# Low part of layer 1's transposed attention rows: made by GpSimd from a ScalarE copy, with the output product's high parts first

### Which function is being tuned?

```python
# q: layer-normed x, k = v = context; B = 8 blocks of 128 tokens, 32 heads of 16, 8 key groups
scores = jnp.einsum('bghnd,bgsd->bghns', query, key) / D_HEAD ** 0.5
scores = jnp.where(mask, scores, jnp.finfo(scores.dtype).min)
attention = jax.nn.softmax(scores, axis=-1)
out = jnp.einsum('bghns,bgsd->bghnd', attention, value)
out = out.transpose(0, 3, 1, 2, 4).reshape(b, n, D_MODEL)
return out @ w_out.T        # x = x + tanh(g) * this
```

### Which lines change?

For blocks 0 to 6, ScalarE follows its high copy with a second copy of the same transposed rows from PSUM into `hrow`, as plain float32. GpSimd then subtracts the high part from that copy, after its two `shift1` of an odd step, where before VectorE subtracted it from PSUM at the head of the next step. Block 7 stays with VectorE. In `rows_out` the eight matmuls that have the high part of the rows as weights come first and wait for the high part and the second copy; the four with the low part come after and wait for the low part. In the old code the three products of each `k` stood together and all waited for the low part. `normT_copy`, which writes the same half of `hrow`, waits for the low part too.

```diff
--- before.py
+++ after.py
@@ -307,6 +307,7 @@
         o1_row = sem("o1_row")
         o1_T = sem("o1_T")
         o1_hi = sem("o1_hi")
+        o1_out = sem("o1_out")
         o1_lo = sem("o1_lo")
         y1_mm = sem("y1_mm")
         y1_acc = sem("y1_acc")
@@ -802,6 +803,14 @@
                 if k < QUADS1:
                     for half in range(2):
                         shift1(k, half)
+                if tasks1(k + 1)[0] is not None:
+                    b = tasks1(k + 1)[0]
+                    pool.wait_ge(o1_hi, b + 1)
+                    pool.wait_ge(o1_out, b + 1)
+                    if b >= 2:
+                        pool.wait_ge(y1_mm, b - 1)
+                    pool.tensor_tensor(OT1[:, b % 2, 1], hrow[:, b % 2, :].rearrange("p (k t) -> p k t", k=KT),
+                                       f32(OT1[:, b % 2, 0]), ALU.subtract).then_inc(o1_lo, 1)
                 if 1 <= k <= 2:
                     late_low(C_WOUT + 2 * k - 2)
                     late_low(C_WOUT + 2 * k - 1)
@@ -1072,10 +1081,13 @@
             def rowsT_high(b):
                 act.wait_ge(o1_T, b + 1)
                 act.copy(OT1[:, b % 2, 0], task_bank(b).rearrange("p (k t) -> p k t", k=KT)).then_inc(o1_hi, 1)
+                if b < B - 1:
+                    act.copy(hrow[:, b % 2, :], task_bank(b)).then_inc(o1_out, 1)
 
             def normT_copy(b):
                 act.wait_ge(ln_T, 3 * B + b + 1)
                 act.wait_ge(o1_T, b + 1)
+                act.wait_ge(o1_lo, b + 1)
                 act.copy(hrow[:, b % 2, :], task_bank(b)).then_inc(g1_xt, 1)
 
             def expert_highs(k):
@@ -1490,8 +1502,6 @@
                 if third is not None and third < B - 2:
                     choose(third, 1)
                     choose(third, 2)
-                if first is not None:
-                    rowsT_low(first)
                 if k == 0:
                     dve.wait_ge(gs_mm, 1)
                     dve.scalar_tensor_tensor(out=gw1[:, :, :], in0=bank[7][:, 0:NE].unsqueeze(1).broadcast_to([P, KT, NE]),
@@ -1931,8 +1941,17 @@
             def rows_out(b):
                 if b == 0:
                     pe.wait_ge(chunk_split, C_REST)
+                if b < B - 1:
+                    pe.wait_ge(o1_hi, b + 1)
+                    pe.wait_ge(o1_out, b + 1)
+                else:
+                    pe.wait_ge(o1_lo, b + 1)
+                for k in range(KT):
+                    for part in range(2):
+                        pe.matmul(task_bank(b), OT1[:, b % 2, 0, k, :], hilo(wout_r, k)[part], start=k == 0 and part == 0, stop=False)
                 pe.wait_ge(o1_lo, b + 1)
-                mm = contract(pe, task_bank(b), [(hilo(OT1[:, b % 2], k), hilo(wout_r, k)) for k in range(KT)])
+                for k in range(KT):
+                    mm = pe.matmul(task_bank(b), OT1[:, b % 2, 1, k, :], hilo(wout_r, k)[0], start=False, stop=k == KT - 1)
                 mm.then_inc(y1_mm, 1)
 
             def rows_of_X(b):
```

### What did one profiled run look like?

How to read it: one execution, slowest core, us unless ns; L and a number is a source line. 1 busy time by engine, 2 the same in 40 slices (tenths; PEclk the granted TensorE clock), 3 DMA queues, 4 the chain that set the end, 5 groups by cost and what they waited for, 6 DMA issues and landing times.

```text
span 1057.3 us, 15763 instructions
## 1 busy us (share of the span) xinstructions
PE 1025.5 (97%) x5861; PEld 856.9 (81%) x5861; DVE 604.2 (57%) x1045; ACT 509.6 (48%) x1179; POOL 415.3 (39%) x334
## 2 busy tenths in 40 slices
PE   7999989999999999999999999999999999998897
PEld 5888878888888888888888888887888867776686
DVE  6712345554555455554554555775675868997643
ACT  4322255555454555554544554553223457876342
POOL 1500343333333333333333332453611557787253
PEclk9999999999999999999999999999999999999799
DMA  9836632222222222222222222232100211122320
GB/s 290 250 105 193 190 99 90 91 90 90 90 86 78 78 89 91 90 90 91 89 81 75 85 90 91 93 106 70 41 1 16 78 48 51 53 59 73 112 98 22
DMA packets 80698, 97.87 MB, mean 93 GB/s; under 512 B 8670, under 2 KB 43230, under 8 KB 80624
## 3 DMA queue, kind: packets, MB, share of 16 engines
q1 hardware_dynamic: 78224, 92.66, 27.8%
q0 software_dynamic: 2400, 4.21, 1.3%
HBM read 77.70 MB, written 22.81 MB: 95 GB/s over the span
## 4 chain that ended last, share of the span: by engine, by line
PE 85%; DVE 6%; ACT 3%; issue 2%; DMA 2%; POOL 1%; SPq 1%; POOLq 0%; DVEq 0%; ACTq 0%
PE PS L441 23%; PE PS L442 23%; PE PS L443 23%; PE PS L1721 5%; PE PS L2066 4%; PE PS L1894 1%; POOL work L798 1%; PE PS L1907 1%; DVE max L1461 1%; PE PS L1610 1%; DVE work L1454 1%; ACT work L1070 1%; DMA Kscr<-arena 1%; PE PS L1954 1%; PE PS L2031 1%
## 5 line engine op out<-in xcount | busy, mean ns | idle before, releaser
L441 PE MATMUL PS<-arena 128*128 128x512 f32 (+1 forms) x1016 | 373.9, 368 | 12.2 <-DVE arena L1177 7.2
L443 PE MATMUL PS<-arena 128*128 128x512 f32 (+1 forms) x1016 | 369.5, 364 | 0.0
L442 PE MATMUL PS<-arena 128*128 128x512 f32 (+1 forms) x1000 | 363.8, 364 | 0.0
L736 POOL TENSOR_TENSOR work<-work,rinv 128x1024 f32<-128x1024 f32 x64 | 121.2, 1893 | 337.2 <-DVE rinv L1279 337.2
L441 PEld LDWEIGHTS PS<-arena 128*128 128x128 f32 x1016 | 192.3, 189 | 45.4 <-DVE arena L1177 8.8
L443 PEld LDWEIGHTS PS<-arena 128*128 128x128 f32 x1016 | 192.1, 189 | 30.7
L442 PEld LDWEIGHTS PS<-arena 128*128 128x128 f32 x1000 | 189.7, 190 | 27.9
L946 ACT ACTIVATE work<-PS,nmax 128x256 f32<-128x256 f32 x256 | 119.0, 471 | 67.7 <-DVE nmax L1263 67.7
L1263 DVE TENSOR_REDUCE nmax<-PS 128x2 f32<-128x512 f32 x128 | 87.7, 687 | 76.7 <-PE PS L443 76.7
L939 ACT CAST arena_end<-PS 128x512 fp32r<-128x512 f32 x64 | 37.5, 586 | 177.3 <-PE PS L443 177.3
L441 PE MATMUL PS<-arena,arena_end 128*128 128x512 f32 x264 | 109.3, 414 | 0.6 <-DVE arena_end L1272 0.6
(11 more groups left out here) (178 smaller groups left out, 1332.2 us busy)
## 6 DMA issues: line engine op xcount, KB each, us to landing
arena<-Kscr SPq DMA_DIRECT2D x64, 256.0 KB, 3.0
arena<-Vscr SPq DMA_DIRECT2D x64, 256.0 KB, 2.6
raw<-in_Wq SPq DMA_DIRECT2D x32, 256.0 KB, 3.5
Kscr<-arena SPq DMA_DIRECT2D x32, 256.0 KB, 2.8
Vscr<-arena SPq DMA_DIRECT2D x32, 256.0 KB, 2.9
raw<-in_Wo SPq DMA_DIRECT2D x32, 256.0 KB, 3.5
raw<-in_expertT SPq DMA_DIRECT2D x32, 256.0 KB, 2.8
XR<-XW SPq DMA_DIRECT2D x8, 257.0 KB, 3.9
```

The source lines that it names most:

```text
L441: pe.matmul(acc, w[0], m[0], start=first, stop=False)
L442: pe.matmul(acc, w[0], m[1], start=False, stop=False)
L443: return pe.matmul(acc, w[1], m[0], start=False, stop=last)
L736: pool.tensor_tensor(pr, pr, rinv[:, c % 2, :].unsqueeze(2).broadcast_to([P, QUAD, KEYS]), ALU.mult).then_inc(p_norm, 1)
```

### How fast was the old version?

| | |
|---|---|
| time, median of 3 runs (lowest to highest) | 1058.86 us (1058.48 to 1060.65) |
| the profiled execution's own time | 1059.06 us |
| its span | 1057.3 us |
| busy over the span: PE, DVE, ACT, POOL | 97%, 57%, 48%, 39% |
| busy in 910 to 925 us (15 us): PE, DVE, ACT, POOL | 14.66, 14.31, 12.37, 10.80 us |
| granted TensorE clock in 910 to 925 us | 1.00 |
| POOL subtraction of 128x512 into fp32r (line 741), mean | 1292 ns |
| ACT copy of PSUM into `hrow` (line 1079), one of 128x512 | 0.60 us |

### What happened to the run time?

New time over old: 1.003, so close to no change.

| kernel | median of its runs | ratio to the kernel before (95% interval) |
|---|---|---|
| before | 1058.66 us (1056.28 to 1060.84, 14 runs) | |
| changed | 1062.46 us (1059.69 to 1063.97, 14 runs) | 1.003 (1.002 to 1.004) |

The change makes the kernel slower by 0.3%: the ratio stands for about 3.2 us (2.1 to 4.2), and the two medians lie 3.8 us apart. The profiled execution took 1060.89 us, with a span of 1059.1 us. The two profiled spans are only 1.8 us apart. They don't measure the change well: the changed kernel's run was 1.49 us late (855.92 against 854.43 us) at ScalarE's copy of one of the queries, ahead of all that the change touches, and the one before lost time in other places, where its granted clock was lower: 1.4 us of it at one group of eight matmuls, which took 3.51 us at a granted clock of 0.60 in 999 to 1003 us, against 2.11 us at 1.00.

A forecast was written before the change was run, and what follows sets the result against it. Engines hand work around in rings with little room; the ring through ScalarE's copies and the transposes back grows 0.2 to 0.3 us a block, 1.2 to 2 us in all, tail at most 0.5: 1060.4 us, range 1056.6 to 1062.6.

The forecast's parts named there:

- The mechanism: ScalarE's new copy, put in front of the value rows' copy, makes the transposes back late: 0.5 us of new work against 0.15 us of slack.
- The likeliest case: Whole kernel: a time within 0.2% of the kernel before, chance 0.50, against 0.33 for slower and 0.17 for faster.
- The term that was too small: Ring through ScalarE's copies and TensorE's transposes back: grows by 0.2 to 0.3 us a block, 1.2 to 2 us over six or seven.
- slack before the transposes back: Between the end of the value rows' copy (922.40) and TensorE's transposes back (922.55): 0.15 us to take up new work.
- small gaps elsewhere: Other short gaps along the lengthened ring, taken off to reach a growth of 0.2 to 0.3 us a block; no separate size.
- the predicted ring: Transposes back, output product, next transposes, odd step's scores and exponential, next high copy: few gaps, growing 0.2 to 0.3 us a block.
- The expected gain: VectorE's next mask addition, freed of subtraction and waiting: about 0.3 us a block, not 1.1, because it also needs the scores.
- its idle time before the next shift: GpSimd: the 1.29 us subtraction fits in 1.79 us of idling; the low part comes within the high products' 1.8 us.
- The counter-case: VectorE's ring binds and ScalarE absorbs the copy: 0.3 to 0.5 us gained per block, about 1056 us; faster got 0.17.

### Why was the prediction right, and which term was too small?

- **The main cause.** ScalarE's new 128x512 copy stands in front of its copy of the value rows (the attention's result on its way to the transposes back) and makes that 0.49 us later in every block. The value rows were already just in time. With nothing but a copy of that size added to the kernel before, a block took 14.41 us against 13.93 and the kernel 1.0028 (1.0017 to 1.0039) of the time. With the new copy moved behind the copy of the value rows and all else of the change kept, a block took 13.93 us and the kernel 1.0003 (0.9993 to 1.0013). The changed kernel has 14.39 us and 1.003 (1.002 to 1.004).
- **Side and range.** The prediction was 1060.4 us, with 1056.6 to 1062.6 as its range, and took a loss for likelier than a gain. The measured 1062.46 us lies just inside, with 0.14 us to spare, where single runs of the changed kernel went up to 1063.97 us: that it lies inside and not just outside is in part luck. The mechanism, the late copy of the value rows, was named and is what the runs show. The likeliest case, though, was a change of less than 0.2%, and it was 0.3%: the loss came out at a little over twice the 1.5 us that was forecast.
- **The term that was too small.** The prediction took a loss of 0.2 to 0.3 us a block: 0.5 us of copy, less 0.15 us of slack before the transposes back and less "small gaps elsewhere". Measured, it was 0.45 to 0.49 us in each of blocks 1 to 6, 2.78 us from block 0's high copy to block 6's, and 0.49 us once more on the way to block 7's (9.63 us before, 10.12 after): 3.27 us. The gap before the transposes back shrank from 0.15 us to 0.05. The transposes, which now really waited, ran 0.66 us where they had run 0.60. So 0.1 us was taken up and more than half of that was given back. No other small gap took up any of it: the 0.46 us by which the even step's maximum was late came whole to the next high copy, 10.32 us behind that maximum in both kernels.
- **The way by which it comes through.** The prediction followed the late copy through the transposes back, the output product, the next transposes, the odd step's scores and its exponential. That ring is real but was not the first to bind. The shorter way is a buffer: the second half's mask addition writes where the value rows lie and waits for the transposes back, so the whole even step (both maxima, both shifts, the exponential, the values) is late. That wait already bound in the kernel before: without it a block there took 13.80 us and not 13.93. With the value rows in a stretch of their own and that wait gone, a block of the changed kernel took 14.18 us: 0.21 of the 0.46 us came back. With that wait gone in both, a block takes 14.18 us with the change and 13.80 without: the predicted ring grew by at least 0.38 us, itself more than the 0.2 to 0.3 that I gave it, and in that run VectorE waited 0.93 us for the odd step's scores. The prediction had missed the wait for the transposes back, since in the profile of before it shows as no idle time: the two mask additions stood as one group. They took 2.47 us, though, and take 2.34 where the wait is gone.
- **The expected gain.** About 0.3 us a block was to come free where VectorE no longer subtracts ahead of the mask addition. None did. The first mask addition does begin earlier, 0.93 us behind the high copy and not 1.23, but the second one waits for the transposes back, 0.77 us in the changed kernel and still 0.33 us with the new copy moved behind. Where that wait was removed and the copy put out of the way too, a block took 13.85 us with the subtraction on GpSimd and 13.80 us with it on VectorE. With it on GpSimd the odd step's mask addition waited 0.55 us for its scores. So VectorE's subtraction was off the ring that binds, though VectorE was busy for 80.84 of 86 us.
- **GpSimd.** It was to fit its subtraction into its idle time before the next shift. It did: 1.28 us of work and the idle time fell from 1.79 to 1.01. The low part was ready at 926.27, before the eight high products ended (the low ones began at 927.64 without a wait). Taken together with what VectorE saves, GpSimd's work and the order of the products cost nothing measurable: with only the copy moved, a block took the 13.93 us of before. They were not tried one by one.
- **The counter-case.** That ScalarE would absorb the copy and the time fall to about 1056 us was given 0.17. ScalarE does have idle time, a fifth of the stretch (69.47 of 86 us busy before), but not at the place where the copy was put: the copy alone, added to the kernel before, cost the whole 0.48 us a block.
- **The busy share of TensorE.** It is 97% of the span in both kernels, and says nothing of the loss. The Trainium skill, in Perfetto Trace Analysis, section Identifying the Most-Contended Engine, calls matmul busy time a poor measure of how close TensorE is to its roofline, because matmuls are pipelined, and names MFU (the matmul work done as a share of the peak) and the share of weight loads instead. No run here shows how close TensorE is to it. In 878 to 964 us, where the change made each block 3% longer, the matmuls' share fell from 97% to 95% and that of the weight loads from 75% (64.90 of 86 us) to 73% (62.74). Both tell that less was done in the same time, and neither tells why: the loss has to be read from the waits.

### What carries over to other kernels?

When work is moved off a busy engine in a ring of in-order engines, what matters is what stands behind the new work on the engine that takes it. Put a helper's extra operation behind the operation that others wait for: here one line's place in ScalarE's list was worth 0.3% of the kernel, and the work itself nothing measurable. Before sizing a gain, look for waits that show no idle time because two things end nearly together. A buffer shared with an earlier result is one: here it was hidden in a pair of operations that took 2.47 us where 2.34 would do, and it already set the pace.

### What did the runs show of the hardware?

GpSimd needs a copy in SBUF because, by the Trainium skill (GPSIMD Engine Reference, section Key points), it cannot access PSUM. No run here has GpSimd read PSUM. What the runs do show is the price of that road: for 128x512, VectorE's subtraction from PSUM took 0.69 us, and the same through ScalarE and GpSimd takes 0.47 to 0.49 us of ScalarE's list (the copy is recorded as 0.59 us, and the next operation begins before it ends) and 1.28 us of GpSimd's.

A wait of 0.1 us can stand in a profile without any idle time of its own. Two mask additions of 128x1024 in a row took 2.34 to 2.36 us in the three runs where the second had no buffer to wait for, and 2.47 us where it waited for the transposes back.
